# Loads of the tail in parts and earlier, and the late sweep's loads and stores in another order

**Profiler page.** The page is one execution under the profiler, slowest core; times in us unless marked ns, Lnnn a source line. Parts: engine busy times, 40 slices in busy tenths (PEclk is TensorE's granted clock), DMA queues, the critical chain, the costliest instruction groups (busy, mean ns, idle before and its releaser), DMA issues.

```text
span 2618.1 us, 105940 instructions; the slowest of 8 cores (2600.4 to 2618.1 us)
## 1 busy us (share of the span) xinstructions
PE 2405.6 (92%) x48731; PEld 1432.8 (55%) x48731; DVE 840.6 (32%) x1356; ACT 2224.9 (85%) x2675; POOL 104.7 (4%) x112
## 2 busy tenths in 40 slices
PE   5999788999999999999999999899999998999899
PEld 2455444566556656665665555555555555555444
DVE  4666673222122222221222212121211212344565
ACT  3334466999999999999999999999999999999373
POOL 1000001000000000000000000000000004000100
PEclk9999999999999999999999999999999999999999
DMA  9422786231322142132115112312221226010301
GB/s 187 138 66 66 222 261 195 103 134 44 90 92 81 35 140 83 51 105 78 44 51 187 67 67 99 107 51 83 99 99 42 92 75 163 3 34 10 91 33 65
DMA packets 68623, 244.47 MB, mean 93 GB/s; under 512 B 20820, under 2 KB 27092, under 8 KB 51800
## 3 DMA queue, kind: packets, MB, share of 16 engines
q1 hardware_dynamic: 31496, 185.10, 20.7%
q0 software_dynamic: 36256, 52.43, 9.2%
q10 hardware_dynamic: 432, 0.16, 0.0%
HBM read 214.61 MB, written 41.94 MB: 98 GB/s over the span
## 4 chain that ended last, share of the span: by engine, by line
ACT 52%; PE 38%; DVE 4%; DMA 3%; issue 3%; DVEq 0%; POOL 0%; SPq 0%; ACTq 0%; POOLq 0%
ACT Pr L1279 51%; PE PS L994 7%; PE PS L973 6%; PE PS L1032 5%; PE PS L808 4%; PE PS L792 3%; PE PS L1003 3%; PE PS L1141 2%; PE PS L1151 2%; DMA Vp<-x_k 2%; DVE bst L366 1%; PE PS L1059 1%; PE PS L776 1%; DMA xT_d<-xTg 1%; PE PS L1131 1%
## 5 line engine op out<-in xcount | busy, mean ns | idle before, releaser
L1279 ACT ACTIVATE Pr<-PS 128x912 bf16<-128x912 f32 x2304 | 1922.0, 976 | 63.4 <-PE PS L973 63.2
L973 PE MATMUL PS<-qT,kT 64*128 64x228 bf16 x9216 | 700.0, 261 | 112.8 <-ACT Pr L1279 101.4
L994 PE MATMUL PS<-Pr,Vp 128*32 128x228 bf16 x18432 | 754.7, 264 | 18.2 <-issue 14.2
L973 PEld LDWEIGHTS PS<-qT,kT 64*128 64x128 bf16 x9216 | 328.5, 94 | 573.4 <-ACT Pr L1279 487.5
L1003 PE MATMUL PS<-Pr,f 128*32 128x228 bf16 x9216 | 623.5, 259 | 3.6 <-issue 3.5
L994 PEld LDWEIGHTS PS<-Pr,Vp 128*32 128x32 bf16 x18432 | 403.9, 95 | 172.6 <-issue 166.0
L1032 PE MATMUL PS<-xTg,wkq 128*32 128x512 bf16 (+1 forms) x4704 | 316.5, 369 | 0.0
L533 DVE TENSOR_SCALAR kT<-PS,tab_s 128x512 bf16<-128x512 f32 x112 | 84.1, 751 | 576.9 <-PE PS L1032 576.9
L1003 PEld LDWEIGHTS PS<-Pr,f 128*32 128x32 bf16 x9216 | 252.4, 98 | 5.1 <-issue 4.5
L792 PE MATMUL PS<-wvB,xTg 128*128 128x512 bf16 x648 | 156.9, 388 | 0.0
L1032 PEld LDWEIGHTS PS<-xTg,wkq 128*32 128x32 bf16 x4704 | 120.3, 95 | 37.2 <-issue 0.5
(11 more groups left out here) (167 smaller groups left out, 1655.9 us busy)
## 6 DMA issues: line engine op xcount, KB each, us to landing
xTg<-xT_d SPq DMA_DIRECT2D x112, 1024.0 KB, 4.9
Vp<-x_k SPq DMA_DIRECT2D x13, 2048.0 KB, 16.3
v_d<-vst POOLq DMA_DIRECT2D x32, 512.0 KB, 6.2
xT_d<-xTg SPq DMA_DIRECT2D x16, 1024.0 KB, 8.8
Vp<-v_d POOLq DMA_DIRECT2D x32, 512.0 KB, 8.7
E<-x_k SPq DMA_DIRECT2D x3, 2048.0 KB, 14.8
wkq<-w_qk POOLq DMA_DIRECT2D x16, 256.0 KB, 8.1
kT<-x_k SPq DMA_DIRECT2D x2, 2048.0 KB, 17.1
```

Source lines behind the costliest of these rows:

```text
L973: m = e.matmul(PS[:, o:o + CW], kT[64 * h:64 * h + 64, k0:k0 + 128], qT[64 * h:64 * h + 64, qs:qs + CW], start=True, stop=True, tile_posit ...
L994: m = e.matmul(PS[32 * q:32 * q + 32, 3072:3072 + CW], Vp[:, v0 + 32 * q:v0 + 32 * q + 32], Pr[:, a:a + CW], start=(t == 0 and kb == 0), s ...
L1279: a = e.activation(out=Pr[:, 912 * (i % 6):912 * (i % 6) + 912].rearrange("p (h m) -> p h m", h=2), in_=bank(2 * (i % 3), 2).rearrange("p ...
```

**Starting point.**

| | us |
|---|---|
| median of 3 runs | 2624.05 (2618.17 to 2636.51) |
| profiled execution, its own time | 2620.01 |
| its span, slowest core (3) | 2618.1 |
| spans of the 8 cores | 2600.4 to 2618.1 |
| TensorE matmul busy | 2405.6 (92%) |
| ScalarE busy | 2224.9 (85%) |
| VectorE busy | 840.6 (32%) |

**Computes.**

```python
v = x @ w_v + b_v                                   # x: the layernormed input
wattn = softmax(wq @ wk.T * SCALE + w_bias)         # within windows of 64
wout = wattn @ wv
attn = softmax(q @ k.T + g_bias)                    # over all 8192 keys
out = attn @ vg
x = x + (wout + out) @ w_out + b_out
# feed-forward, on the layernormed x; x_prev is x shifted by one token
xr = mu_r * x + (1 - mu_r) * x_prev
xk = mu_k * x + (1 - mu_k) * x_prev
x = x + sigmoid(xr @ W_r.T) * (square(relu(xk @ W_k.T)) @ W_v.T)
```

**Modification.** It reorders the SyncE queue of the late sweep (store 4 follows the load of group 6, group 7's load goes ahead of group 9's), computes the statistics in the order 6, 8, 7, 9 and on, each one earlier or in other places, and cuts the loads of the tail (x, the four weights) and the later value loads into parts with a wait of their own each. `x2` and `f_wkT` are loaded during the attention's pairs 4 and 5; parts of `x3` and `f_wvT` in the last chunk, as its tiles are used up.

```diff
@@ -118,7 +118,12 @@
     UDONE.append(UDONE[-1] + sum(1 for (_, _, c1) in _s if c1 == 8))
 
 
-LOOK = {5: (7,), 6: (8, 9)}
+LOOK = {4: 8, 5: 7, 6: 9, 7: 10, 8: 11, 9: 12, 10: 13, 11: 14, 12: 15}
+
+
+def stat_no(g):
+
+    return {7: 8, 8: 7}.get(g, g)
 
 
 
...
@@ -294,7 +303,7 @@
             for j in range(4):
                 e.dma_start(out=x_blk(0, j), in_=g_["x_k"][128 * j:128 * (j + 1), :]
                             ).then_inc(s_x0[j], 16)
-            for g in (1, 2, 3, 4, 5, 6, 8, 9, 7, 10, 11, 12, 13, 14, 15):
+            for g in (1, 2, 3, 4, 5, 6, 8, 7, 9, 10, 11, 12, 13, 14, 15):
                 if g == 2:
                     e.wait_ge(s_ww1, 32)
                     e.wait_ge(s_wv1, 16)
@@ -306,7 +315,7 @@
                             in_=g_["x_k"][512 * g:512 * (g + 1), :].rearrange("(j p) m -> p j m", p=128)
                             ).then_inc(s_x[x_slot(g)], 16)
 
-                for q in {3: (0,), 4: (1,), 5: (2,), 6: (3,), 7: (4, 5), 10: (6, 7)}.get(
+                for q in {3: (0,), 4: (1,), 5: (2,), 6: (3, 4), 9: (5,), 10: (6, 7)}.get(
                         g, (g - 3,) if g > 10 else ()):
                     e.wait_ge(s_xe, 4 * (q + 1))
                     e.dma_start(out=xT_d[q], in_=xTg[:, 4096 * (q % 2):4096 * (q % 2 + 1)]
@@ -328,22 +337,23 @@
                         e.wait_ge(s_ud, last + 1)
                     e.dma_start(out=xTg[:, 4096 * (m % 2):4096 * (m % 2 + 1)], in_=xT_d[g]
                                 ).then_inc(s_xl[m % 2], 16)
-
-            for i in range(NOWN):
-                if i == 0:
-                    e.wait_ge(s_v, BPP * (NP - 1))
-                if i == 1:
-                    e.wait_ge(s_ud, UBASE[NP - 1])
-                if i == 3:
-                    e.wait_ge(s_v, BPP * NP)
-                e.dma_start(out=XT[i].rearrange("p (j m) -> p j m", j=4),
-                            in_=g_["x_k"][512 * i:512 * (i + 1), :].rearrange("(j p) m -> p j m", p=128)
-                            ).then_inc(s_tx[i], 16)
-                if i == 0:
-                    e.dma_start(out=BO[:, :], in_=g_["b_out"].broadcast_to((128, 1024))
-                                ).then_inc(s_bo, 16)
-                    e.wait_ge(s_ud, UBASE[NP - 1])
-                    e.dma_start(out=xh, in_=g_["x_k"][2556:2560, :]).then_inc(s_xh, 16)
+                    if p == 4 and g % 4 == 2:
+
+                        e.dma_start(out=xt_blk(2, g // 4), in_=x_rows(2, g // 4)).then_inc(s_tx[2], 16)
+
+            e.dma_start(out=BO[:, :], in_=g_["b_out"].broadcast_to((128, 1024))).then_inc(s_bo, 16)
+            e.wait_ge(s_ud, UBASE[NP - 1])
+            e.dma_start(out=xh, in_=g_["x_k"][2556:2560, :]).then_inc(s_xh, 16)
+            for j in range(4):
+                e.wait_ge(s_v, BPP * (NP - 1) + 3 + 2 * j)
+                e.dma_start(out=xt_blk(0, j), in_=x_rows(0, j)).then_inc(s_tx[0], 16)
+            for j in range(4):
+                e.wait_ge(s_v, BPP * (NP - 1) + 12 + 3 * j)
+                e.dma_start(out=xt_blk(1, j), in_=x_rows(1, j)).then_inc(s_tx[1], 16)
+            for j in range(4):
+
+                e.wait_ge(s_v, BPP * NP - BPC + (8 * j + 7) // 3 + 1)
+                e.dma_start(out=xt_blk(3, j), in_=x_rows(3, j)).then_inc(s_t3[j], 16)
             for g in range(NOWN):
                 for j in range(4):
                     e.wait_ge(s_y1, 8 * g + 2 * (j + 1))
...
@@ -480,6 +490,8 @@
                         vector_lnorm(e, 8 * g + s - 1)
                     if g == 0 and 3 <= s <= 6:
                         vector_stats(e, 2, s - 3)
+                    if g == 3 and 5 <= s <= 8:
+                        vector_stats(e, 6, s - 5)
                     if s == (7 if g == 0 else 6):
                         vector_rstd(e, g + 2)
             for i in range(16):
@@ -494,33 +506,34 @@
             g, u0 = NOWN, SU[NOWN]
             for j in range(4):
                 vector_v(e, u0 + j, g, j, 0, j == 3)
-                vector_stats(e, 6, j)
+                if j == 1:
+                    vector_rstd(e, 6)
+            vector_stats(e, 8, 0)
             e.wait_ge(s_um, u0 + 5)
             e.wait_ge(s_lv, 32)
             e.tensor_copy(out=lvb[1][:, 512 * 3:512 * 4], in_=bank((u0 + 4) % 3)).then_inc(s_ev, 1)
             vector_k(e, u0 + 5, g)
+            vector_stats(e, 8, 1)
             vector_q(e, u0 + 6, g)
+            vector_stats(e, 8, 2)
             e.wait_ge(s_lv, 33)
             e.reciprocal(out=rl[:, 0:32], in_=bank(6)[:, 0:32]).then_inc(s_lr, 1)
             e.wait_ge(s_lr, 33)
             e.tensor_tensor(out=O3[:, :, 0:HQ], in0=bank(5)[:, 0:32].rearrange("p (c t) -> p c t", c=8),
                             in1=rl[:, 0:32].rearrange("p (c t) -> p c t", c=8), op=AL.mult
                             ).then_inc(s_lnm, 1)
-            vector_rstd(e, 6)
+            vector_stats(e, 8, 3)
             for g in range(NOWN + 1, NG):
                 u0 = SU[g]
-                ahead = LOOK.get(g, (g + 3,) if g + 3 < NG else ())
                 for j in range(4):
                     vector_v(e, u0 + j, g, j, 0, False)
-                    for a in ahead[:1]:
-                        vector_stats(e, a, j)
+                    if j == 0 and g == NOWN + 1:
+                        vector_rstd(e, 8)
+                    if g in LOOK:
+                        vector_stats(e, LOOK[g], j)
                 vector_k(e, u0 + 4, g)
-                if ahead:
-                    vector_rstd(e, ahead[0])
-                for a in ahead[1:]:
-                    for j in range(4):
-                        vector_stats(e, a, j)
-                    vector_rstd(e, a)
+                if g in LOOK:
+                    vector_rstd(e, LOOK[g])
 
         def vector_unit(e, u):
             p, kind, g, j = UNIT_OF[u]
@@ -1037,10 +1050,10 @@
             if c0 == 0:
                 e.wait_ge(s_ue, u)
                 if kind == "oph" or kind == "op":
-                    e.wait_ge(s_wo, 16)
+                    e.wait_ge(s_wo, 16 * 8)
                     e.wait_ge(s_o, (NP - 1) * NCH + (chunk_of(g) if kind == "op" else 0) + 1)
                 elif kind == "k0":
-                    e.wait_ge(s_wk, 16)
+                    e.wait_ge(s_wk, 16 * 8)
                     e.wait_ge(s_mx, 8)
                 elif kind == "th":
                     e.wait_ge(s_nmh, 1)
...
@@ -1167,7 +1180,7 @@
                     for i in range(8):
                         tensor_op(e, i)
                     e.wait_ge(s_oe, 8)
-                    e.wait_ge(s_wr, 16)
+                    e.wait_ge(s_wr, 16 * 8)
                 if g + 1 < NOWN:
                     tensor_t2(e, g + 1, 0)
                     tensor_t2(e, g + 1, 1)
...
@@ -1256,21 +1269,22 @@
                     if 2 <= s <= 8:
                         scalar_tle(e, 8 * g + s - 2)
             scalar_tle(e, 31)
+            scalar_root(e, NOWN + 2)
             scalar_group(e, NOWN + 1)
             e.wait_ge(s_ls, 33)
             e.wait_ge(s_lv, 32)
             e.activation(out=PL[0][64:128, 0:64].rearrange("p (h m) -> p h m", h=2),
                          in_=bank(3, 2).rearrange("p (h m) -> p h m", h=2)[64:128, :, 0:32],
                          func=AF.Exp, bias=wb1[64:128, :], scale=0.125).then_inc(s_le, 1)
-            scalar_root(e, NOWN + 2)
+            scalar_root(e, 8)
             for g in range(NOWN + 1, NG - 1):
                 scalar_norm(e, g + 1, 0)
                 for j in range(4):
                     if j < 3:
                         scalar_norm(e, g + 1, j + 1)
                     scalar_xt(e, g + 1, j)
-                for a in LOOK.get(g, (g + 3,) if g + 3 < NG else ()):
-                    scalar_root(e, a)
+                if g in LOOK:
+                    scalar_root(e, LOOK[g])
 
         def scalar_attention(e):
             for i in range(NP * TPP):
@@ -1389,13 +1403,15 @@
 
         def pool_vload(e, p, quarters=(0, 1, 2, 3)):
             for i in quarters:
+                if p >= 2:
+                    e.wait_ge(s_v, BPP * (p - 1) + 5 * i + 1)
                 a = 8192 * (p % 2) + 2048 * i
                 e.dma_start(out=Vp[:, a:a + 2048], in_=v_d[p][:, 2048 * i:2048 * (i + 1)]
                             ).then_inc(s_vp[p % 2][i], 16)
 
-        def pool_whole(e, dst, nm, s):
-            e.dma_start(out=dst.rearrange("p (c m) -> p c m", c=8),
-                        in_=g_[nm].rearrange("(c p) m -> p c m", p=128)).then_inc(s, 16)
+        def pool_part(e, dst, nm, c, s):
+
+            e.dma_start(out=dst, in_=g_[nm][128 * c:128 * (c + 1), :]).then_inc(s, 16)
 
         def gpsimd_program(e):
             e.memset(gm[:, 3:4], 1e-5).then_inc(s_eps, 1)
@@ -1451,24 +1467,33 @@
                         e.wait_ge(s_vs[0], 16 * 16)
                         e.wait_ge(s_vs[1], 16 * 16)
                     pool_vload(e, p + 1)
-            e.wait_ge(s_s, TPP * (NP - 1))
-            pool_whole(e, w_o, "w_out", s_wo)
-            e.wait_ge(s_v, BPP * (NP - 1))
```

(49 more changed lines are left out.)

**Predicted.** The prediction took TensorE to bound most of the sweep, and ScalarE's exponentials, with TensorE close behind, the attention. Sweep 16 us and end 7 us off, together 23 us: 2624 becomes 2601 us, between 2588 and 2614.

**After the run.** Change in run time: -0.57%.

| | before | changed |
|---|---|---|
| median of 20 runs each, us | 2624.12 | 2618.24 |
| range, us | 2618.17 to 2790.21 | 2597.74 to 2828.18 |
| profiled execution, its own time, us | 2620.01 | 2619.06 |
| its span, slowest core, us | 2618.1 | 2617.3 |
| spans of the 8 cores, us | 2600.4 to 2618.1 | 2591.6 to 2617.3 |

The ratio of the changed kernel to the kernel before is 0.9943, with a 95% interval of 0.9924 to 0.9962: 15 us less, about 2609 us. The ratio leaves out the runs in which the cores of a die had a lowered clock and took some per cent longer, and the medians and ranges of the table hold them.

What follows compares the result with a forecast made beforehand.

Steps and rivals of the forecast that it cites:

- The late sweep, forecast at 16 us off: Sweep before the attention: issuing group 4's store before three 2 MB loads and x7 before x9 saves 16 us.
- A statistics pass moved into group 3 may give back 2 us: Late sweep: computing a statistics pass earlier, in group 3, may lose 2 us of the gain.
- The 10.4 us wait should go whole, with its clock: Late sweep: the 10.4 us wait for the copy into xTg disappears, and its clock loss of about 4 us too.
- a fifth of the waits for the normalised x: Late sweep: of the other 20.2 us of waits, for the normalised x, a fifth goes, 4 us.
- The attention "at zero": Attention: the change only spreads loads; TensorE's large wait, 98.9 us, is on exponentials, none on a transfer, so no gain.
- The end, 7 us: Tail: loading x3 in four parts as values are consumed removes TensorE's wait and keeps it warm, 7 us off.
- the wait counted as 5.7 us: Tail: TensorE's 5.7 us idle for its first eviction of the output projection is removed.
- the clock, counted as 1 us: Tail: without that wait the engine stays warm, 1 us more.
- The rival: Late-sweep stall moves to the attention's first value loads, tail parts arrive late; both gains lost plus some 8 us, 2632 us.

**Why the prediction came out inside its range.**

The change made the kernel 15 us faster (ratio 0.9943). The main cause is in the last head pair and the tail, 13 us by the stages (5.3 and 7.6): loads that used to be issued in a burst at the start of the last pair are spread, and the last x group (x3) is loaded in parts before the attention ends. It is not in the sweep, where two thirds of the forecast gain lay. The forecast of 2601 us was 8 us too low.

- **The late sweep, forecast at 16 us off.** This step failed. The attention started 1.7 us earlier in the profiled execution. With the old sweep put back and all else as changed, the ratio was 0.9959 beside the change's 0.9943: about 4 us, though the intervals overlap. Three kernels with the changed sweep (the changed one and two that differ from it in the tail's loads alone) started the attention 3.5 us earlier on average than the two with the old one. That is the sum of two things: group 3, the last with windowed attention, ended 6.0 us later, and the stretch from there to the attention took 153.3 us instead of 162.8, 9.5 us less.
- **"A statistics pass moved into group 3 may give back 2 us".** This term was too small by a factor of three. Group 3's end, seen by the issue of group 8's x load, moved from 271.4 to 277.4 us on average, and from 271.6 to 278.7 us on core 1. The pass was put among VectorE's short steps of the windowed attention, on which TensorE waits: TensorE's busy time from 250 to 280 us fell from 28.8 to 24.4 us (core 2 of both kernels). With this pass put back into group 4 and the new order of transfers kept, the attention started at 424.2 us, against 432.6 us in the changed kernel and 430.8 us on average of the three, and the ratio was 0.9910. VectorE's mean busy share of 32% over the span said nothing of this: from 250 to 280 us it was busy for 20.8 of 30 us before.
- **"The 10.4 us wait should go whole, with its clock", and a fifth of the waits for the normalised x.** These terms, 18 us in sum, were too large by about half. The wait went. Without the misplaced pass the sweep ends 10.1 us before the old one (434.3 to 424.2), and with it the stretch behind group 3 gained 9.5 us. The clock from 280 to 305 us stayed low (0.86 instead of 0.84) and rose only behind it, from 0.87 to 0.96 between 305 and 340 us. The waits for the normalised x stayed (19.6 to 22.6 us on the eight cores, 18.2 to 21.6 before). In place of the wait on the store (21.02 us in the chain, with one of 16.32 us on a load) stand two of 20.74 and 15.44 us, both on loads of x. With half the bytes of six groups left out both are gone, but 18 us of the waits for the normalised x remain, and the chain of VectorE, ScalarE and TensorE gives 11.6 us per group. Even so the stretch behind group 3 took 150.5 us, 12.3 us less than before: even with fewer bytes the 18 us were not there to be had. How much of the remaining time the bytes cost, 1 to 5 us, rests on single executions.
- **The attention "at zero".** Missed, by 5.3 us. The prediction looked for waits on transfers in TensorE's list and found none, but the effect of transfers stands there as "issue" (15.1 us from 480 to 2390 us on average of the cores, and 9.4 us in the changed kernel). With the loads at the start of the last pair issued at once again, the last pair took 258.9 us instead of 255.2, with single stops of TensorE on issue of up to 3.3 us. A further 1.4 us lie in the seventh chunk, where `f_wrT` was loaded in one piece; that part wasn't put back alone. The Trainium skill, "Runtime: NRT & Kernel Launch", section "Instruction fetch mechanics", says that each engine's sequencer fetches its next block of instructions, 16 KiB, over a DMA queue of its own, and that this is mostly hidden. The trace agrees with the first: the queue of kind "instruction" moved 6.36 MB in 388 packets, 16.4 KB each. That these fetches are what was late is an inference from the two, since no row ties a stop to a packet; that the burst causes the stops is shown.
- **The end, 7 us.** The size was right: 7.6 us less. With x3 alone loaded after the last value product this stretch was 199.7 us instead of 191.7, while the last chunk was 1.0 us shorter. Of the terms, the wait counted as 5.7 us shrank by 5.1 us (6.3 to 1.2 on average), and the clock, counted as 1 us, gave more: the first 32 matmuls took 7.07 us instead of 9.87 on the two profiled cores. That the 1 us lost in the last chunk nearly makes up for it is luck.
- **The rival** (the stall moves to the first value loads of the attention, and the tail's parts come late, 2632 us) did not come at its size: the first seven pairs took 1.1 us more. A trace of it may be there. TensorE's longest stop on issue between 437 and 480 us was 1.5 to 5.2 us before, 3.5 on average, and is 3.4 to 6.7 us, 5.2 on average, in the changed kernel; with the pass put back it was 0.7 to 4.2 us, so the new order alone doesn't bring it.

So the range held the time because a gain that was not seen (5.3 us) and one sized well (7.6 us) made up for most of one that was oversized (16 us forecast, about 4 measured). Only the end came as forecast; that the rest added up to a time inside the range is luck.

**What to carry to other kernels.**

Large loads issued together cost twice: what waits for them, and TensorE's stops on issue while the DMA engines are full. Here both went when each part was issued as its place became free; cutting the loads into parts was not enough as long as the parts were issued at once. Work moved "ahead" onto an engine with a low mean share must be checked against that engine's part in the chain at the new place: here four short steps of statistics, about 5 us, cost 6 us. And where a stall is removed from a stage whose transfers are at 0.9, look for the next limit at a similar height: here it took half of the gain.

**What the runs showed of the hardware.**

With the DMA engines full (share of about 1.0 or more for 30 us or longer) TensorE stopped for up to 4.0 us at a time without a wait (2.5 to 4.0 us at the longest on the eight cores before, 1.4 to 3.3 us with the burst put back). With the same bytes spread out no stop was longer than 1.0 us, though two cores had a single stretch of 10 us at a share of 1.00 or 1.01. After the stop the granted clock of a 10 us stretch was 0.73, that is, part of it at the lower of the two levels, 1.2 GHz. Apart from that, four of eight cores of one execution ran at a mean granted clock of 0.81 for over 100 us at the start of the attention while TensorE was busy at 117 to 118 of 120 us, and took 14 to 19 us longer to the end of the seventh pair; the other four, with the same program, did not. Why is not known. In the late sweep the most that a core moved in the stretches read, of 25 to 37 us, was 333 GB/s, at a share of 1.00 (the kernel with the statistics of group 6 put back into group 4, core 3, 340 to 368 us):

```profile
340.00:368.00 28.00, 25.40 (x170) 13.25 (x168) 23.44 (x48) 20.14 (x22) 2.26 (x3) 1.00 1.00 333
```

The Trainium skill, "DMA: Bandwidth & Descriptors", section "Specifications", gives about 358 GB/s as one core's share of the HBM; the trace stays 7% below it.
